# One block for both stages of a decoder layer: the second stage's head placed among the first stage's last steps, and the context split placed later

### What is the reference?

```python
def reference(x, ctx, ...):          # x: 64 x 128 x 128, ctx: 64 x 77 x 128, 16 heads of 64
    x = x + L0_attn(layernorm(x))            # causal linear attention, features elu(. @ proj) + 1
    x = x + L0_xattn(layernorm(x), ctx)      # softmax cross-attention, own layernorms of both sides
    return x + layernorm(x) @ sign(W_ffn).T

def L0_attn(x):
    q, k = elu(x @ Wq @ proj) + 1, elu(x @ Wk @ proj) + 1     # per head
    v = x @ Wv
    num, den = causal_sum(q (k v)), causal_sum(q k) + 1e-6
    return (num / den) @ Wo

def L0_xattn(lat, ctx):
    q, (k, v) = ln(lat) @ Wq, split(ln(ctx) @ Wkv)
    return softmax(clip(q k^T / 8, -11, 11)) @ v @ Wo + bo
```

### Which lines change?

Both stages' lists stand in one block: each engine's first list takes the pieces of the second stage's head as functions and calls them among its own last steps (steps 3 to 7 of the last group, and the drain behind it). So that both can live at once, buffers of the second stage are laid over buffers of the first, and PSUM banks of the second stage are numbered anew. In the loop of the second stage the context split moves behind the transposed probabilities' copy on ScalarE, and behind the sums on VectorE. Lines that are only indented anew are left out.

```diff
 # --- TensorE, first stage, group(); p is the step
+                    if last and p == 5:
+                        pe.wait_ge(misc_free, use(g, first, last, "end"))
+                        head_5()                  # ct_transposes(1, None, B_MISC)
+                    if last and p == 6:
+                        pe.wait_ge(ek_done, U)
+                        head_6()                  # wv_transposes(0)
+                    if last and p == 7:
+                        head_7()                  # wv_transposes(1); wait ctn_ready; lt_transposes(1, B_MISC)
 # --- TensorE, behind the first stage's last group
+                head_features((0, 1))             # g_heads(0, (0, 1), ctn_hi, ctn_lo, 0)
                 wo_step(NP - 3, U - 3)
                 ot_transposes(NP - 2, U - 2)
+                pe.wait_ge(wvt_ev, 2)
+                w_products(0)
+                pe.wait_ge(norm_done, U)
+                w_products(1)
+                w_products(2)
                 wo_step(NP - 2, U - 2)
                 ot_transposes(NP - 1, U - 1)
+                head_features((2, 3))
+                pe.wait_ge(wvo_ev, 1)
+                w_products(3)
                 wo_step(NP - 1, U - 1)
-                fin_transposes(use(NG - 1, False, True, "end"), NG)
+                fin_transposes(use(NG - 1, False, True, "end"), NG, B_OT)
+                head_values()                     # vo_step, vo_step, v_step, as before
 # --- ScalarE, first stage: group() and behind it
+                    if last and p == 5: head_5()         # ct_hi_step(1, B_MISC)
+                    if last and p == 6: wv_t_step(0)
+                    if last and p == 7: head_7()         # wv_t_step(1); lat_hi_step(1, B_MISC)
...
+                head_features((0, 1))
                 ot_hi_step(U - 2)
+                w_vo_step(0); w_vo_step(1); w_vo_step(2)
                 ot_hi_step(U - 1)
+                head_features((2, 3))
+                w_vo_step(3)
                 acc_to_sbuf(NG)
+                head_values()
 # --- GpSimd, first stage: group() and behind it
+                    if last and p == 3:
+                        norm_apply(pool, norm_ctx, CX[:, 0:GB, :], cn, C, 0, cn_ready)
+                    if last and p == 5:
+                        norm_apply(pool, norm_lat, X[:, 0:GB, :], ln_x, 128, 0, lnx_ready)
...
-                norm_apply(pool, norm_ctx, CX[:, 0:GB, :], cn, C, 0, cn_ready)
-                norm_apply(pool, norm_lat, X[:, 0:GB, :], ln_x, 128, 0, lnx_ready)
 # --- VectorE, first stage: group() and behind it
+                    if last and p == 6: head_6()         # ct_lo_step(1, 0, B_MISC)
...
-                ot_lo_step(U - 2)
                 normalise(NP - 1, U - 1, True)
+                ot_lo_step(U - 2)
+                head_features((0, 1))
+                head_latent()                     # lat_lo_step(1, B_MISC)
                 ot_lo_step(U - 1)
-                residual(NG - 1, NG)
+                head_features((2, 3))
+                residual(NG - 1, NG, B_OT)
 # --- PSUM banks of the second stage
-            P_ACC, P_G, P_S, P_PT, P_MISC = 0, 1, 3, 5, 7
+            P_ACC, P_G, P_S, P_PT, P_MISC = 7, 2, 0, 4, 6
-            W_BANKS = (P_ACC, P_PT, P_S, P_S + 1)
+            W_BANKS = (B_QK, P_PT, P_PT + 1, B_QK)
 # --- TensorE, second stage, group(), q == 0
+                        if first:
+                            pe.wait_ge(misc_free, use(NG - 1, False, True, "end") + 1)
                         v_step(2, 0, ct_hi, ct_lo, at("v0"))
 # --- ScalarE, second stage, group()
-                        if q == 2 and not last:
-                            ct_hi_step(g + 2)
                         exp_part(q, u, (0, 1))
 ...
                         exp_part(q, u, (2, 3))
                         if previous:
                             pt_inner_ev(u - 1)
+                        if q == 2 and not last:
+                            ct_hi_step(g + 2)
 # --- VectorE, second stage, group()
                         if more:
                             g_lo_part((q + 1) % NQ, QH * (u + 1), (2, 3))
-                        if q == 2 and not last:
-                            ct_lo_step(g + 2, m_use(g, first, last, "ct"))
                         exp_sums(u, q)
+                        if q == 2 and not last:
+                            ct_lo_step(g + 2, m_use(g, first, last, "ct"))
 # --- one block
-            with nc.Block() as block: ...         # first stage
-            with nc.Block() as block: ...         # second stage
+            with nc.Block() as block:
+                @block.tensor
+                def _(pe):
+                    *head, run = b_tensor(pe)
+                    a_tensor(pe, *head)
+                    run()
...
```

More of the change, by code:

```diff
@@ L253, in asem @@
             def asem(name):
[L254 to L261, removed]
+                return sem(name)
+            xt_hi, xt_lo, xtn_hi, xtn_lo = (x_space[:, i * W:(i + 1) * W] for i in range(4))
+            e_q, r_q, e_k, r_k = (f_space[:, i * W:(i + 1) * W] for i in range(4))
+            fq, fk = (fqk_space[:, i * 2 * W:(i + 1) * 2 * W].rearrange("r (z w) -> r z w", z=2) for i in range(2))
             am = asb("a_am", [128, 2, 2, GB, S])
@@ L268, in decoder_layer @@
             ot_hi, ot_lo = asb("a_ot_hi", [128, W], F32R), asb("a_ot_lo", [128, W], F32R)
[L269 removed]
+            acc_sb = ln_x[:].rearrange("s b d -> s (b d)")
             B_QK, B_MISC, B_A, B_O, B_OT, B_ACC = 0, 1, 2, 4, 6, 7
@@ new lines, in a_sync, with load_x @@
+            def a_sync(sp):
+                def load_x(c):
+                    even, odd = slice(x_cut[c], x_cut[c + 1], 2), slice(x_cut[c] + 1, x_cut[c + 1], 2)
+                    sp.dma_start(X[:, even, :], x[even].rearrange("b s d -> s b d")).then_inc(x_in[c], 16)
+                    for here, there in (S_HALVES, S_HALVES[::-1]):
+                        sp.dma_start(X[here, odd, :], x[odd, there].rearrange("b s d -> s b d")).then_inc(x_in[c], 16)
+                sp.dma_start(raw[0], wq1).then_inc(w_in["wq1"], 16)
+                load_x(0)
+                sp.dma_start(raw[1], wk1).then_inc(w_in["wk1"], 16)
+                sp.dma_start(rawv1, wv1).then_inc(w_in["wv1"], 16)
+                sp.dma_start(raw[2], wq2).then_inc(w_in["wq2"], 16)
+                sp.dma_start(raw[3], wkv2[:, 0:INNER]).then_inc(w_in["wk2"], 16)
+                sp.dma_start(rawo1.rearrange("r (p d) -> r p d", d=D),
+                             wo1.rearrange("(p r) d -> r p d", r=128)).then_inc(w_in["wo1"], 16)
+                sp.dma_start(ffn_raw[:], w_ffn).then_inc(w_in["ffn"], 16)
+                load_x(1)
+                load_x(2)
+                for dst, src in ((lnl_w_sb, lnl_w), (lnl_b_sb, lnl_b), (lnc_w_sb, lnc_w), (lnc_b_sb, lnc_b),
+                                 (bo_sb, bo2)):
+                    sp.dma_start(dst[:], src.rearrange("(d o) -> d o", o=1)).then_inc(small_in, 16)
+                sp.wait_ge(t_mm, 4)
+                sp.dma_start(rawv2[:], wkv2[:, INNER:2 * INNER]).then_inc(w_in["wv2"], 16)
+                sp.dma_start(rawo2[:].rearrange("r (p d) -> r p d", d=D),
+                             wo2.rearrange("(p r) d -> r p d", r=128)).then_inc(w_in["wo2"], 16)
+                sp.wait_ge(p_mm, len(dests))
+                sp.wait_ge(s_lo, 2)
+                sp.dma_start(CX, ctx_in.rearrange("b c d -> c b d")).then_inc(ctx_loaded, 16)
+                sp.wait_ge(x_in[2], X_PARTS)
+                sp.wait_ge(small_in, 5 * 16)
@@ L641, in v_turn @@
                         if p < GB:
-                            if not first:
-                                act.wait_ge(av_done, NP * g)
-                            v_evac(p, 1, NP * g + p + GB + 1)
+                            v_half(p, 1, xtn_hi, xtn_lo, use(g, first, last, f"v{p}"))
                         elif not last:
-                            act.wait_ge(av_done, NP * g + NP // 2)
-                            v_evac(p - GB, 0, NP * g + p + GB + 1)
-                    def group(g, first, last):
-                        for p in range(NP):
-                            u = NP * g + p
-                            two = not (last and p >= NP - 2)
-                            if two:
-                                exp_q_step(u + 2)
-                            v_turn(g, p, first, last)
-                            if not (first and p < 2):
-                                ot_hi_step(u - 2, first and p == 2)
-                            if two:
-                                exp_k_step(u + 2)
-                            if p in (0, 2):
-                                copy_over(p // 2)
-                            if p == 2 and not first:
-                                acc_to_sbuf(g)
-                            if p == P_XT and not last:
-                                xt_hi_evac(g + 2)
-                            if first and p < 2:
-                                high_part(6 + p)
-                            if first and p == 1:
```

(297 more changed lines are left out.)

1669 lines of the change are left out of this document (706 added, 963 removed).

### What does the profiler show before the change?

One profiled execution on the slowest core, in us unless ns is written; L12 is line 12 of the kernel. 1 busy time (PEld: TensorE's weight loads), 2 busy tenths in 40 slices (PEclk: granted clock), 3 DMA queues, 4 the chain that ended last, 5 costly groups with the idle time before them and its releaser, 6 DMA issues. The chain is left out here.

```text
span 1337.0 us, 46770 instructions
## 1 busy us (share of the span) xinstructions
PE 1296.0 (97%) x18133; PEld 1079.7 (81%) x18133; DVE 1059.3 (79%) x2486; ACT 991.2 (74%) x2008; POOL 462.8 (35%) x462
## 2 busy tenths in 40 slices
PE   8899999999999999999978999999999999999995
PEld 7788888888888888888757888888888888888884
DVE  5887777787777777777746888898888888988874
ACT  6777777778777787777737787777777777777772
POOL 2222222222222222222224443535544434354431
PEclk9999999999999999999979999999999999999998
DMA  9300000000000000000000011100011111000110
GB/s 245 88 3 1 0 0 0 0 0 0 0 0 0 0 0 0 0 0 0 2 2 26 27 34 33 33 27 18 22 33 33 33 33 33 26 14 26 33 35 16
DMA packets 41825, 29.39 MB, mean 22 GB/s; under 512 B 3195, under 2 KB 36923, under 8 KB 41787
## 3 DMA queue, kind: packets, MB, share of 16 engines
q1 hardware_dynamic: 41627, 28.82, 7.8%
q10 hardware_dynamic: 160, 0.03, 0.0%
HBM read 17.83 MB, written 11.01 MB: 22 GB/s over the span
## 5 line engine op out<-in xcount | busy, mean ns | idle before, releaser
L730 POOL TENSOR_TENSOR a_fq<-a_e_q,a_r_q 128x512 f32<-128x512 f32 x128 | 164.8, 1287 | 465.5 <-ACT a_e_q L606 465.5
L1042 POOL TENSOR_TENSOR b_pm<-b_e,b_rsum 128x1024 f32<-128x1024 f32 x64 | 122.5, 1915 | 354.6 <-DVE b_rsum L1526 354.6
L768 DVE TENSOR_TENSOR a_am<-PS,causal 128x512 f32<-128x512 f32 x256 | 164.3, 684 | 29.0 <-PE PS L422 29.0
L603 ACT ACTIVATE a_r_q<-PS 128x512 f32<-128x512 f32 x128 | 76.7, 599 | 146.8 <-PE PS L350 146.8
L786 DVE TENSOR_TENSOR a_ot_lo<-PS,a_ot_hi 128x512 fp32r<-128x512 f32 x128 | 88.5, 691 | 92.2 <-ACT a_ot_hi L625 92.2
L430 PEld LDWEIGHTS PS<-a_v,a_am 64*64 64x64 f32 x6144 | 119.0, 134 | 48.6 <-issue 48.6
L430 PE MATMUL PS<-a_v,a_am 64*64 64x65 f32 x6144 | 142.9, 222 | 7.1 <-DVE a_on L781 2.9
L1504 DVE TENSOR_TENSOR b_g_lo<-PS,b_g_hi 128x308 fp32r<-128x308 f32 x256 | 110.8, 472 | 43.3 <-ACT b_g_hi L1330 43.3
L422 PE MATMUL PS<-a_fq,a_fk 64*64 64x128 f32 (+1 forms) x4096 | 109.7, 244 | 1.1 <-issue 1.1
L1369 ACT ACTIVATE b_e<-PS 128x308 f32<-128x308 f32 x256 | 107.1, 433 | 4.3 <-PE PS L1073 2.6
L1330 ACT ACTIVATE b_g_hi<-PS 128x308 fp32r<-128x308 f32 x256 | 103.9, 434 | 6.5 <-PE PS L1073 4.7
(11 more groups left out here) (213 smaller groups left out, 3734.2 us busy)
## 6 DMA issues: line engine op xcount, KB each, us to landing
vo_there<-rawv SPq DMA_DIRECT2D x64, 104.0 KB
b_vo<-vo_there SPq DMA_DIRECT2D x32, 208.0 KB
CX<-in_ctx SPq DMA_DIRECT2D x1, 2464.0 KB
out_x<-X SPq DMA_DIRECT2D x16, 128.0 KB, 1.9
out_x<-X SPq DMA_DIRECT2D x32, 64.0 KB, 2.1
X<-in_x SPq DMA_DIRECT2D x2, 768.0 KB, 13.3
rawv<-in_L_attn_Wq SPq DMA_DIRECT2D x1, 512.0 KB, 3.6
rawo<-in_L_attn_Wk SPq DMA_DIRECT2D x1, 512.0 KB, 4.9
```

Of the source, the lines that this page charges most:

```text
L730: pool.tensor_tensor(fq[:, p % 2], e_q[:], r_q[:], ALU.add).then_inc(fq_done, 1)
L768: dve.tensor_tensor(am[:, p % 2, j].rearrange("k (c e) s -> k c e s", e=2), PS[:, B_A + j, :].rearrange("k (c e s) -> k c e s", e=2, s=S), ...
L1042: pool.tensor_tensor(pm[:, q % 2].rearrange("s p i b c -> s (p i) b c"), keys, factor.broadcast_to([128, 2 * QH, 2, KM]), ALU.mult).then_i ...
```

### What were the times without the change?

| | us |
|---|---|
| median of three runs (1338.81 to 1340.45) | 1339.14 |
| the profiled execution's own time | 1338.7 |
| its span | 1337.0 |
| TensorE matmul busy in it | 1296.0 (97%) |
| VectorE busy | 1059.3 (79%) |
| ScalarE busy | 991.2 (74%) |
| GpSimd busy | 462.8 (35%) |

### Faster or slower?

New time over old: 1.0177, so slower.

The kernel became slower: 1363.78 us (1361.68 to 1366.53) against 1339.80 us, a ratio of 1.0177 with a 95% interval of 1.0149 to 1.0204. The profiled execution took 1365.6 us, with a span of 1363.6 us, 26.6 us more than before.

The account below looks back on a forecast made before the run. TensorE was taken to set the pace where the first stage hands over to the second. 1339.1 - 13.7 (joint) + 1.0 (later context split) = 1326.4 us; predicted 1326.5 us, range 1321.5 to 1332.5.

Parts of the forecast that it names:

- 13.7 us saved at the joint: Hand-over from first to second stage: interleaving both lists was to shorten 27.43 us to 13.7 us, saving 13.7 us.
- 1.0 us lost in the loop of the second stage: Later context split: a stall of 0.2 to 0.4 us against 0.17 us gained, over 15 groups 1 us lost net.
- the new stall of TensorE behind the later split: Second stage's loop: VectorE's split ends about 807.02, the product needing it began at 806.81; 0.2 to 0.4 us per group.
- The prediction's way to the other side: Late split stalls TensorE 1 us in 15 groups, joint gives back only 9 us: 1345 us; slower by over 0.2%: 0.03.
- The gain per group: Second stage's loop: the later split removes the 0.17 us a score product waits for ScalarE's exponentials, in each of 16 groups.
- dense mix: At the joint: about 12.5 us of remaining work fills the waits for output splits and should keep the clock near 1.
- cost next to nothing: Context, latent and weight transposes, about 1.9 us, move ahead of the last two tiles into TensorE waits of 1.89 and 1.00 us.

### Why was the prediction wrong?

The prediction had two terms: 13.7 us saved at the joint of the stages, and 1.0 us lost in the loop of the second stage. The first measured 11.2 us; the second measured 37.8 us and decided the result.

**The main cause.** The later context split made the loss: placed behind the reciprocal, its second operation on VectorE was held until GpSimd's product had ended, 1.86 us in place of 0.38, and TensorE waited for it. With the split put back into its old place on both engines and all else as changed, the kernel took 1327.66 us, 0.9906 of the time before (0.9872 to 0.9941). With the late split alone in the old kernel it took 1380.47 us (one run), and the second stage 666.2 us against 629.7.

**The step that failed** is the new stall of TensorE behind the later split, which the prediction put at "0.2 to 0.4 us" per group. It took the split's length from its old place, saw that it would end where the reciprocal ends now, and so let two instructions change places without asking what the reciprocal sets off. It sets off GpSimd's product of probabilities (1.91 us), and the split's second operation, which reads and writes SBUF, then ends only 0.17 to 0.18 us behind that product, in all 15 groups: 1.86 us in place of 0.38. With the split one instruction earlier, ahead of the reciprocal, every instance took 0.38 us again and the kernel 1331.79 us. The Trainium skill says of this, on the page "SBUF — State Buffer", section "SBUF: two separate sides", that GpSimd shares a port pair with VectorE's operations in a two-port mode or with two SBUF inputs, and that whoever starts first holds it for the whole instruction. The trace agrees: GpSimd's product ran from 838.15 to 840.06, and VectorE's operation, begun at 838.37, ended at 840.23; which mode it ran in, no row shows. The output split, which reads PSUM, was not held: two of its operations took 1.25 us from 828.53, while the same product ran from 828.84.

The trace of the kernel before had the sign of it, in step 2 of the group that the prediction read:

```profile
800.57 1.08 DVE L93 TENSOR_SCALAR b_mean_ffn<-m_sum 128x4 f32<-128x4 f32 x1
800.57 1.05 POOL L171 TENSOR_TENSOR b_ln_x<-X,b_mean_lat 128x512 f32<-128x512 f32 x1
...
807.25 1.91 POOL L1042 TENSOR_TENSOR b_pm<-b_e,b_rsum 128x1024 f32<-128x1024 f32 x1 [3.33 <-DVE b_rsum L1526]
```

An operation of VectorE on four columns took 1.08 us beside a product of GpSimd, where the same line without one takes 0.17 us. The last row names the reciprocal as what releases the long product.

**One wait was not seen.** The prediction checked one consumer of the split, the feature product of the next step. The value product just ahead of it uses the PSUM bank that the split's first operation releases, and it waited too, 0.8 us in each of 14 groups (10.7 us). Its lateness makes this wait, not the hold: with the split ahead of the reciprocal up to 0.4 us of it is left, in 13 places.

**The clock was not priced.** Two waits of 0.74 and 1.02 us, 2 us apart, in a stage that is otherwise full, were followed by a stretch at 0.50 of the clock, that is at the lower of its two levels, 1.2 GHz. It cost some 1.7 us in each of 9 groups, 15.3 us in all, 40% of the loss. With single waits of 0.4 us the clock stayed at 1.00 from the first score group to 1300 us. Why it fell in 9 groups and not in the other 5 stays open.

**The prediction's way to the other side** was right in kind: it let the late split stall TensorE by 1 us in each of 15 groups and came to 1345 us. It counted one wait per group, 15 us, where two made 24.9 us, and nothing for the clock; slower had a chance of 0.03.

**The gain per group was right and did not matter.** The wait for exponentials, 2.5 us in all, did go. It was all that the prediction counted on the gain side. With only ScalarE's half of the split late, VectorE's output split came late, with 7.1 us of new waits, and the kernel took 1332.63 us.

**The joint** was forecast to save 13.7 us, and the first score group came 11.2 us earlier. Of these, 1.1 us were there ahead of every moved piece: the same product on TensorE in the first stage's last group began at 653.27 in place of 654.34. So the moved pieces gave 10.1 us. From the last tile to the first score group it was forecast at 13.7 us long and took 14.1, all at full clock, as the prediction expected of a dense mix. What was missed lies ahead of it: the transposes were to "cost next to nothing", and the last tile ended 2.1 us later (682.00 against 679.90), 3.2 us with the lead of 1.1. The cause seems to be GpSimd's context normalisation, moved into step 3 of the last group, where VectorE works out the latent's variance. The timelines of VectorE, before and after:

```profile
661.15 0.16 DVE L89 TENSOR_TENSOR m_sum<-st 128x4 f32<-128x4 f32 x1
...
661.50 0.17 DVE L93 TENSOR_SCALAR b_mean_lat<-m_sum 128x4 f32<-128x4 f32 x1
```

```profile
660.07 0.86 DVE L89 TENSOR_TENSOR m_sum<-st 128x4 f32<-128x4 f32 x1
...
661.12 1.00 DVE L93 TENSOR_SCALAR b_mean_lat<-m_sum 128x4 f32<-128x4 f32 x1
```

Two operations on four columns grow from 0.16 and 0.17 us to 0.86 and 1.00 while GpSimd runs (658.89 to 662.09). TensorE's next wait, up to 665.80, is 2.51 us for VectorE, where it was 0.80 us before, and from 665 to 670 us its clock is 0.66. No run moved that normalisation alone, so this is read from the traces, not shown.

### What carries over to other kernels?

When an instruction moves behind another, look at what that other one releases on a third engine, and not only at the two that change places: here a 0.25 us reciprocal stood between an operation of 0.38 us and one of 1.86 us. VectorE's operations between SBUF buffers that another engine waits for are safest where GpSimd is idle. An operation that is several times its usual length beside GpSimd, already in the trace before a change, is the sign to look for. In a loop that keeps TensorE full, a wait is to be priced with the clock behind it: here 25 us of waits in pairs cost another 15 us, and single waits of 0.4 us none.

### What did the runs show of the hardware?

The time for which VectorE is held does not go by the size of its own operation: one of 4 columns took 1.00 us in place of 0.17, and one of 308 columns 1.86 us in place of 0.38, both beside a product of GpSimd; the longer one ended 0.17 to 0.18 us behind the product each time. Not every operation that reads SBUF was held: the statistics of 128 columns (L146) took 0.275 to 0.295 us throughout, beside GpSimd's products or not. TensorE's clock fell after waits of 0.74 and 1.02 us close together, in 9 of 14 groups with the same program, and not after single waits of 0.4 us in 13 groups or of up to 0.5 us in 15.
